# Zero products for TensorE in its idle places, a third bank for the first sample's in_proj, and a new order of issue

### What does this kernel compute?

```python
x = x + _L0_conv_ref(_gn(x), ...)   # attention, 6 heads, 1024 queries, 256 keys; q, k, v by 3x3 conv and 1x1 conv
x = x + _L1_conv_ref(_gn(x), ...)   # attention across channels, 8 heads
x = x + _L2_conv_ref(_gn(x), ...)   # Mamba: in_proj, conv over 3 steps, scan over 1024 steps, 192 channels x 16 states
x = x + _L3_conv_ref(_gn(x), ...)   # clustering: 4 regions, 16 centers, 8 heads

# the core of _L2_conv_ref
xz = xseq @ in_proj_w.T
xin, z = jnp.split(xz, 2, axis=-1)
...
dA = jnp.exp(dt_t[..., None] * A)
h = dA * h + (dt_t * u_t)[..., None] * B_t[:, None, :]
y = jnp.einsum('bdn,bn->bd', h, C_t)
```

### Which lines change?

`warm_pe` is a new piece, letter K, for TensorE alone: a bf16 product of a column of zeros, broadcast to 128 x 128 weights and 128 x 512 data, into the bank of the sums. Where a group of sums is open, it adds zeros to it; where none is, it starts and stops a group of its own, after the gate has read the last group. TensorE's order has 405 K: 32 ahead of the first piece, 10, 28, 10 and 7 between the first pieces of F, 15 behind the row maxima, 27 ahead of the first output projection, and 58 behind the last sample's scores, among others. Few lie between the first sample's end and the last sample's last block. In the first sample in_proj goes through three banks (`bank[0]`, `bank[1]`, `bk`) and no longer through `yb`, and waits of TensorE for them move. The orders of all engines are new; of them only TensorE's is shown here.

```diff
--- before.py
+++ after.py
 ORDER = {
     "pe": (
-        "FVFFFFFVFFFVFFFFFFFFFFFFFFFFFFAAAAFFAAAAFFAAAAFFAAAAFFAAAAFFAAAAFFFFFAAAAAAAAAAAAAAAAAAAAAAAAAAAAAAAAAAAAAAAAAAAVVAAVVAA"
-        "AAAAAVAAVAAVAVAVAVAAVAAVAAVVVVAAAVVAVVAAAAVVVVVVAVVVAVVVAAVVAVVAVVVAVVAAVVAAACCAAAAAAAAVCACYYACYAACYCYACYCAAAACCYYYFCVVY"
-        "FCVVYCYCYVFFFFFFFFFVCCYYVVVVCCVVFCYCFFFFFFFFFVCCYYYVCYYVVYCYCVVYCYVVCYCYCYAAVVVAAVVAAVVAAVVAAVVAAVVAAVCAVAVCAYCAAYYAAVVA"
-        "AVVCAVCYVCYYAACVYCVAYCAYACYACYACCYAAAYBABACAACAYACACAAYACYAYCYACYAACAYCAACBBAACYAYCYABBYYACBBYCAAYCYCYACBCYYCBCBAAAACCYY"
-        "YFYBFVVCBCBBVVBYCCFFFFFFFFFVVBCCYVVVVBCVYYVBCFBCYYFFFFFFFFFVBCCYYVBYYVVBYCBYBBVVCYVVCYCBAABCYAAVVVVAAVVVAAVVVAAVVAAVCVAA"
-        "VCVCAABBABABYCAAVVAAVVVAAVCBYCBYAAYCVVBCBYBACYBAYYCAYCYACYYYAAAACABACYCAAACBYCABYACYBAACACBYACYABBAACACYYYABBCYYACYYAACB"
-        "BAYCAYCAYCAACBCYYYACBYCCYBCAACAAYCYYYCVVBCVVYBBCBBCYYYVVBCCYVVVVBCVYYVBCCYYBCBYBCBYCVBVBVVBCYCYYVVCYVVBBCYCYCYVVVVVVVVVV"
-        "VVVCCVBVBVCBBCYYCVVVVCYVYVCYYCYYBCBVYVCBBBBYBBBBBCCYBBCYYCYCBBYCYBBCYCYCYCBYBCYBCYCYCYCBCYBCBCBBYBCYYBCYYCBYCBYBCYBCYBCY"
-        "BCYBCBYCYCBBCYYCCYYCCYYCBCBYCYCYBBCYYCBCYBCYBBYCBBYCBCYYCBYBYBBYBBBBBBBBBBBBBBBBBBBBBBBBBBBBBBBBBBBBBBB"),
+        "KKKKKKKKKKKKKKKKKKKKKKKKKKKKKKKKFVFKKKKKKKKKKFFFFVFFFVFFFFFFFFFFFFKKKKKKKKKKKKKKKKKKKKKKKKKKKKFFKKKKKKKKKKFFFFKKKKKKKAAA"
+        "AFFAAAAFFAAAAFFAAAAFFAAAAFFAAAAFFFFFAAKKKKKKKKKKKKKKKAAAAAAAAAAAAAAAAAAAAAAAAAAAAAKKKKAKKAAKKKKKKKKKAKKKKKKKKKKKKKKKKKKK"
+        "KKKKKKKKAAAAKKKKKAAKKKKAVVAAAVVAAAAAAVAAVAAVAVAVAVAAVAAVAKKKKKKKKAAVKKVVVAKKAKKAVVAVVAKKAAAVVVVVVAVVVAVVVAAVVAVVAVVVAVAA"
+        "VAKKKKAKKKKKKKAKKKKAAACCVVKKKKKKAKKKKKKKKKAKKKVAAACAYAKKAACYCYKKKAKKKKKKKKKKKKKKKKKKKKKKKKKKCAAAACCYYYFKKCVVYFCVVKKYCYCY"
+        "FFFFFFFFFCCVVYYCVCVVVYCVYVCFCYCFFFFFFFFFCCYVVCVVYYYYYCYVVCKKYCVVYCYCKKYVCAACVVAACVVCAAVVAAVVAACVVVAACVYCAAVVAAVYAACYYAAY"
+        "CVVAACVYAAVVCVCYAAYYCYYVCAYYVACYCAACYYACYYCKYBAABAKKKKCAKAYCAAACYACACAAACKAYAAACBABYCAYCYAYYAACABBCYYACBBYACYYAACCYYBCAY"
+        "BCYCBYCCAAAACYFBVVCFBBCBBYVVCBYYCBFFCFFVVCCFFVVVVCFFVFBVBYFBYYFFCFFFFCVFFVCFBVVYBYYBYYBVVBYYCYVVCKKYCBBKCVVVAACVCVKKKKKA"
+        "AVVVAACVVAAVVVAAVCVYAACVBAABYYCAAYBAAVVCAAVVVACVABAYYCYYABYVBVCBBBBAACCYYYCAYYABYAKKAKAKAACAKACBAYCAABACKABBCAYAACYYACYY"
+        "ACBBACYYAACYABBYCAYCABBYACAACYAYCAYCBAABCYYCABCYCYYCAACAAYCYYBVVCBBBBVVCYBYCBYCYVVCBYCVVVVCBYVCBYVCBYYCBYBCBBKKKYVVCVVCB"
+        "BVVCVVCYYVVCVCVVVCVVCVVCVVVYBVVBVBCYBYYYVCVVVCVBCVYCBYYYBBCBBYYVCVBYYYBBKKKKKKKKKKKKKKKKBBKKCKKKKCBBCYCYKKYCBBYCYYCBBYCY"
+        "CYCYCBYBCYBCYCYCKKYCKBCYBCBCBBYYBCYYCBYCBYCBYCBYBCYBCYBCYBBCYCKKYCKKBBCYYCKKKKCYCCCYYCYCYYCYBCBBYBCYCBYYCBYCBYBCBYBCYBYB"
+        "YBBBBBKKKKKKKKKKKKKBBBBKKKKKKKKKKKBBBKKKKKKKKKKKKBKKBBBBKKBBBBBBBBBBBBKKKKKKKKKKKKKKKKKKKKKKKKKKKKKKKKKKKKKKKKKKKKKKKKKK"
+        "KKKKKKKKBBBBBBBBBBKKBKKKKKBB"),
...
@@ -244,6 +248,7 @@
         half_lift = sb("half_lift", [128, 1])
         cubic_bias = sb("cubic_bias", [128, 1])
         ones = sb("ones", [128, C])
+        zero = sb("zero", [128, 1], BF16)
         bn = {n: sb("bn_" + n, [C, 6]) for n in ("q", "kv")}
         taps = sb("taps_q", [C, 9, C])
         kv_taps = sb("taps_kv", [C, 9])
@@ -350,8 +355,8 @@
         q_rests = [o_tile[0:C, 0:T], sim[0:C, :]]
         FIRST_PLACE = [((bk if s <= FIRST_IN_SCAN else w0[:, HT:T]), (bb if s == FIRST_IN_SCAN else w0), qparts[s == FIRST_IN_SCAN],
                         q_rests[s == FIRST_IN_SCAN]) for s in range(SAMPLES)]
-        spread = {"u0_0": bank[0], "u1_0": bank[1], "u0_1": yb[:, :], "dbc0": bank[0], "u1_1": bk[:, :], "dbc1": bank[1], "dt0": yb[:, :],
-                  "z0_0": bk[:, :], "z1_0": bank[0], "z0_1": bank[1], "z1_1": bk[:, :], "dt1": bank[0], "dt2": bank[1], "dt3": bank[0]}
+        spread = {"u0_0": bank[0], "u1_0": bank[1], "u0_1": bk[:, :], "dbc0": bank[0], "u1_1": bank[1], "dbc1": bk[:, :], "dt0": bank[0],
+                  "z0_0": bank[1], "z1_0": bk[:, :], "z0_1": bank[1], "z1_1": bk[:, :], "dt1": bank[0], "dt2": bank[1], "dt3": bank[0]}
         in_turn = {**{part: bank[j % 2] for j, part in enumerate(IN_PARTS)}, **{f"dbc{half}": bank[half] for half in range(2)},
                    **{f"dt{g}": bank[g % 2] for g in range(4)}}
         MID_PLACE = [spread if s == 0 else in_turn for s in range(SAMPLES)]
@@ -386,7 +391,7 @@
         dt_pe, abs_act, dt_act, cubic_dve = steps("dt_pe", DT_PE), steps("abs_act", ABS_ACT), steps("dt_act", DT_ACT), steps("cubic_dve", quarters("cubic"))
         log_act, log_dve, skip_act = steps("log_act", quarters("log")), steps("log_dve", quarters("log1p")), steps("skip_act", quarters("skip"))
         LATE_LOADS = 16 * (1 + len(setup_only))
-        MADE = 12
+        MADE = 13
         MADE_TAPS, MADE_DVE, LATE_DVE = 4, 6, 6
         MADE_ACT = 4
 
@@ -907,20 +912,20 @@
                 pe.wait_ge(md.dve.sem, md.dve.number(s, "res1"))
                 yield from project("u0_0")
                 yield from project("u1_0")
+                pe.wait_ge(pr.dve.sem, pr.dve.number(FIRST_IN_SCAN, "k_rest"))
+                pe.wait_ge(pr.act.sem, pr.act.number(FIRST_IN_SCAN, "v"))
                 yield from project("u0_1")
                 pe.wait_ge(in_act.sem, in_act.number(s, "u1_0"))
                 yield from ranks(0)
-                pe.wait_ge(pr.dve.sem, pr.dve.number(FIRST_IN_SCAN, "k_rest"))
-                pe.wait_ge(pr.act.sem, pr.act.number(FIRST_IN_SCAN, "v"))
                 yield from project("u1_1")
                 pe.wait_ge(in_act.sem, in_act.number(s, "u1_1"))
                 yield from ranks(1)
                 yield from steps_of_time(0, in_act, "u0_1")
                 yield from project("z0_0")
-                yield from project("z1_0", (dbc_act, "dbc0"))
-                yield from project("z0_1", (dbc_act, "dbc1"))
-                yield from project("z1_1", (in_act, "z0_0"))
-                yield from steps_of_time(1, in_act, "z1_0")
+                yield from project("z1_0", (dbc_act, "dbc1"))
+                yield from project("z0_1", (in_act, "z0_0"))
+                yield from project("z1_1", (in_act, "z1_0"))
+                yield from steps_of_time(1, cubic_dve, "cubic0")
                 yield from steps_of_time(2, in_act, "z0_1")
                 yield from steps_of_time(3, cubic_dve, "cubic1")
             else:
@@ -1628,6 +1633,17 @@
                 sp.dma_start(cx[n % CBUF][:, :], row).then_inc(c_loaded[n % CBUF], 16)
                 yield
 
+        sums = {"open": False, "closed": 0}
+
+        def warm_pe(pe):
+
+            while True:
+                if sums["closed"] and not sums["open"]:
+                    pe.wait_ge(ys.dve.sem, sums["closed"])
+                nc.tensor.matmul(yb[:, :], zero[:, 0:1].broadcast_to([128, 128]), zero[:, 0:1].broadcast_to([128, HT]),
+                                 start=not sums["open"], stop=not sums["open"])
+                yield
+
         def sum_pe(pe, s, p):
 
             for n in range(SLOTS):
@@ -1639,6 +1655,8 @@
                         pe.wait_ge(ys.dve.sem, ys.dve.number(s - 1, "gate3"))
                 pe.wait_ge(sc.pool.sem, sc.pool.number(s, (f"skip{n}" if n in GROUP_END else f"hc{n}")))
                 nc.tensor.matmul(yb[:, :], ident, hc[n % HCBUF][:, :], start=n in GROUP_START, stop=n in GROUP_END).then_inc(ys.pe.done(f"sum{n}"), 1)
+                sums["open"] = n not in GROUP_END
+                sums["closed"] += n in GROUP_END
                 yield
 
         def sum_dve(dve, s, p):
@@ -1779,16 +1797,17 @@
             for s in range(SAMPLES):
                 yield from sums(engine, s, s % 2)
 
-        def run(engine, name, first, second, late, mid, back, scan, sums):
+        def run(engine, name, first, second, late, mid, back, scan, add):
 
 
 
 
             loads = name == "sp"
             lanes = {"F": lane_f(engine, first), "A": lane_a(engine, second), "V": lane_v(engine, late, mid, loads), "B": lane_b(engine, back),
-                     "C": lane_c(engine, scan), "Y": lane_y(engine, sums)}
+                     "C": lane_c(engine, scan), "Y": lane_y(engine, add)}
+            idle = warm_pe(engine)
             for lane in ORDER[name]:
-                next(lanes[lane], None)
+                next(idle if lane == "K" else lanes[lane], None)
             assert all(next(steps_left, None) is None for steps_left in lanes.values())
 
         block = ctx.enter_context(nc.Block())
@@ -1807,7 +1826,7 @@
         @block.gpsimd
         def _(pool):
             for n, (ap, value) in enumerate(((eps[:, :], GN_EPS), (xpad[:, :], 0.0), (v[0][:, :, :, :], 1.0), (v[1][:, :, :, :], 1.0), (K[KQ:KQ + 3, :, :], 1.0),
-                                             (g_tile[:, 0:2], 0.0), (g3[C:C + 1, :], 1.0), (xp[C:C + 1, :], 1.0), (xT[:, :, C:C + 1], 1.0), (ones[:, :], 1.0),
+                                             (g_tile[:, 0:2], 0.0), (g3[C:C + 1, :], 1.0), (xp[C:C + 1, :], 1.0), (xT[:, :, C:C + 1], 1.0), (ones[:, :], 1.0), (zero[:, :], 0.0),
```

(34 more changed lines are left out.)

### Where does the old version spend its time?

How to read it: one execution, slowest core, us unless ns; L and a number is a source line. 1 busy time by engine, 2 the same in 40 slices (tenths; PEclk the granted TensorE clock), 3 DMA queues, 4 the chain that set the end, 5 groups by cost and what they waited for, 6 DMA issues and landing times.

```text
span 920.9 us, 7730 instructions; the slowest of 8 cores (902.6 to 920.9 us)
## 1 busy us (share of the span) xinstructions
PE 729.1 (79%) x2278; PEld 312.8 (34%) x2307; DVE 620.1 (67%) x993; ACT 467.6 (51%) x752; POOL 388.3 (42%) x352
## 2 busy tenths in 40 slices
PE   4777586957788698797998998989889778867554
PEld 2332133312243242232454543324434323323233
DVE  3254065026558688997678999996986598999432
ACT  2104513898433257866344698583447743443141
POOL 5250100014583323954653429564554375466101
PEclk9878857977799797896797998987989697979775
DMA  5041400121124614243126142533224233323000
GB/s 148 24 74 34 65 0 19 19 72 58 57 69 120 135 39 107 57 130 97 60 61 158 38 84 59 163 92 107 77 78 74 63 108 114 103 81 103 17 1 17
DMA packets 36642, 68.68 MB, mean 75 GB/s; under 512 B 3088, under 2 KB 5776, under 8 KB 36472
## 3 DMA queue, kind: packets, MB, share of 16 engines
q1 hardware_dynamic: 36600, 68.19, 28.8%
HBM read 60.43 MB, written 7.60 MB: 74 GB/s over the span
## 4 chain that ended last, share of the span: by engine, by line
PE 38%; DVE 32%; ACT 14%; issue 6%; DMA 4%; POOL 3%; another core or an unknown queue 2%; SPq 1%; DVEq 0%; POOLq 0%; ACTq 0%
DVE h L1589 14%; PE yb L1641 7%; DVE bb L1581 7%; PE v L879 3%; PE w L523 3%; DMA Q<-q_parts 2%; PE w L580 2%; PE bb L523 2%; DVE P L704 2%; ACT P L652 2%; PE w L611 2%; PE w L609 2%; PE w L552 2%; PE bb L1558 1%
## 5 line engine op out<-in xcount | busy, mean ns | idle before, releaser
L1607 POOL TENSOR_TENSOR hc<-h,cx 128x512 f32<-128x512 f32 x192 | 236.2, 1234 | 274.0 <-DVE h L1589 210.8
L1641 PE MATMUL yb<-hc,w_early 128*128 128x512 f32 x384 | 225.1, 689 | 30.1 <-POOL hc L1607 21.9
L1570 ACT ACTIVATE dA<-dt_first,neg_a 128x512 f32<-128x512 f32 x128 | 91.2, 719 | 129.4 <-DVE h L1589 128.9
L1589 DVE TENSOR_TENSOR_SCAN h<-dA,h,bb 128x512 f32<-128x512 f32 x96 | 122.4, 1275 | 10.1 <-ACT dA L1570 2.1
L1589 DVE TENSOR_TENSOR_SCAN h<-dA,bb 128x512 f32<-128x512 f32 x96 | 116.8, 1217 | 17.1 <-ACT dA L1570 10.4
L1641 PEld LDWEIGHTS yb<-hc,w_early 128*128 128x128 f32 x384 | 75.9, 214 | 94.2 <-POOL hc L1607 46.7
L1581 DVE TENSOR_TENSOR bb<-bb,dtu_first 128x512 f32<-128x512 f32 x128 | 87.4, 683 | 29.9 <-remote 24.0
L1558 PE MATMUL bb<-bcs,sel 128*128 128x512 bf16 x163 | 70.6, 439 | 26.7 <-DVE h L1589 25.3
L704 DVE TENSOR_REDUCE P<-w 128x2 f32<-128x512 f32 x84 | 53.9, 682 | 23.2 <-PE w L552 22.5
L1570 ACT ACTIVATE dA<-dt,neg_a 128x512 f32<-128x512 f32 x64 | 45.5, 718 | 36.6 <-DVE h L1589 36.4
L652 ACT ACTIVATE P<-w 128x512 f32<-128x512 f32 x80 | 47.6, 595 | 25.7 <-PE w L586 25.2
(11 more groups left out here) (415 smaller groups left out, 1196.8 us busy)
## 6 DMA issues: line engine op xcount, KB each, us to landing
cx<-c_rows SPq DMA_DIRECT2D x192, 256.0 KB
Q<-q_parts SPq DMA_DIRECT2D x24, 192.0 KB, 5.5
c_rows<-low SPq DMA_DIRECT2D x8, 256.0 KB, 5.1
q_parts<-P SPq DMA_DIRECT2D x9, 192.0 KB, 5.3
xin<-in_x SPq DMA_DIRECT2D x4, 384.0 KB, 6.6
out<-xc SPq DMA_DIRECT2D x4, 384.0 KB, 3.0
w_late<-in_late SPq DMA_DIRECT2D x1, 1513.5 KB, 10.1
K<-k_parts SPq DMA_DIRECT2D x24, 48.0 KB, 3.9
```

Of the source, the lines that this page charges most:

```text
L1570: nc.scalar.activation(dA[n % DBUF][:, :], dt[p][i2][:, columns(half)], ACT.Exp, scale=neg_a[:, k:k + 1]).then_inc(sc.act.done(f"decay{n}" ...
L1589: nc.vector.tensor_tensor_scan(state_window(n), dA[n % DBUF][:, :], product, carried(n) if half else 0.0, op0=ALU.mult, op1=ALU.add).then_ ...
L1607: nc.gpsimd.tensor_tensor(hc[n % HCBUF][:, :], state_window(n), cx[n % CBUF][:, :], ALU.mult).then_inc(sc.pool.done(f"hc{n}"), 1)
L1641: nc.tensor.matmul(yb[:, :], ident, hc[n % HCBUF][:, :], start=n in GROUP_START, stop=n in GROUP_END).then_inc(ys.pe.done(f"sum{n}"), 1)
```

### How long did it take before?

| what | value |
|---|---|
| time, median of 3 (range) | 918.56 us (918.26 to 922.33) |
| profiled execution: time; span of its slowest core, core 6 | 922.66 us; 920.9 us |
| spans of the 8 cores | 902.6 to 920.9 us |
| mean granted TensorE clock of the cores | 0.830 to 0.852 |
| busy: PE (matmul) / DVE (VectorE) / ACT (ScalarE) / POOL (GpSimd) | 79% / 67% / 51% / 42% |
| chain that ended last, by engine | PE 38%, DVE 32%, ACT 14%, issue 6%, DMA 4%, POOL 3% |

### What was predicted before the run?

The prediction took in-order TensorE, with 38% of the chain of waits and a clock that falls behind idle stretches, as the bound. It summed 918.6 - 15 - 8.5 - 1 + 1 = 895 us and predicted 896, range 882 to 914.

### Did it help?

The kernel now needs 3.7% less time.

The changed kernel takes 885.95 us (median of 4, 883.67 to 899.23) against 918.41 us before: a ratio of 0.9634 with a 95% interval of 0.9588 to 0.968. It is faster by 3.7%, or some 33 us. The medians and ranges in this text hold all executions; the ratios leave out those in which a whole die ran disturbed.

The account below looks back on a forecast made before the run.

Parts of the forecast that it names:

- 15 us from TensorE's clock in the first sample: Up to 250 us: a warmer TensorE shortens the second sample's convolution, output projections and other work, together about 15 us.
- 8.5 us from the clock in the last block: Behind 860 us: TensorE's 30 us of work at clock 0.64 would need 19; less fixed latency, 8 to 9 gained.
- 1 us from the middle: Between 250 and 860 us: little to warm, the new order may give or take a few us; 1 us gained.
- 1 us lost at the head: At the start: 32 products delay the first group norm 6 to 8 us; a first convolution faster by 6 repays that.
- The products of zeros hold the clock up: In TensorE's waits of 3 to 13 us: zero products fill them, so what follows should run at 2.4 GHz.
- The strongest way to slower: Throughout: zeros do not hold the clock, each product takes 0.43 us and overfills waits; about 945 us; chance of slower 0.08.
- Three banks for in_proj: In the first sample's in_proj: three banks change nothing on the path.

### Why was the prediction right, and where two terms were not?

The prediction said 896 us with a range of 882 to 914. The kernel took 885.95 us, 3.7% less than before (ratio 0.9634, interval 0.9588 to 0.968). It had reckoned 15 us from TensorE's clock in the first sample, 8.5 us from the clock in the last block, 1 us from the middle, and 1 us lost at the head. To measure these, one profiled execution of each kernel was cut at the end of the second sample's first residual and at the end of the last gate of the scan. By the mean of the 8 cores the three parts took 244.9, 605.6 and 61.9 us before, and 231.6, 587.5 and 58.7 us after.

That the time fell in the range was partly luck. The mechanism that the change is named for was right, but more than half of the gain came from the middle, which had been priced at 1 us, and the last block gave 5 us less than its term. With 18.1 us for the middle and the other terms as they stood, the sum would have been 918.6 - 15 - 8.5 - 18.1 + 1 = 878.0 us, below the range.

**The main cause.** The gain has two, and neither contains the other. With every zero product taken out and the new orders of issue kept, the kernel took 907.72 us (ratio 0.9873, 0.981 to 0.9935), and the middle of its profiled execution was 587.5 us long, as in the full change, against 605.6 before. With the old orders kept and 292 products put where these have their own waits, it took 902.22 us (ratio 0.981, 0.9767 to 0.9853), with the first part shorter by 10.7 us and the last block by 6.1. The two ratios multiply to 0.9685; the full change measured 0.9634, and the intervals allow for the difference. The largest single part is the middle's 18 us, which the new order brings without any product.

The size of that part is known less well than its sign. The execution of the order alone that was profiled took 900.71 us and is the fastest of four, the others taking 907.46 to 910.09. But in the five kernels with the new order that were cut in this way the middle took 587.5 to 592.5 us, whatever products they had, and in the three with the old one 601.8 to 609.0. The gap between the two groups, 9 us or more, is wider than the 5 us by which the middle differed within the first.

**The products of zeros hold the clock up: right.** The granted clock up to the second sample's residual went from 0.77 to 0.95, and in the last block from 0.65 to 0.95; at 0.5 it is 1.2 GHz, at 1.0 2.4 GHz. Behind a wait now filled with products, a pair of projection instructions takes 1.07 us where it took 1.99. The products run back to back at 0.222 us each (58 in 12.86 us), and the granted clock of that stretch is 1.00. The Trainium skill, in "TensorE: Matmul & The Clock Gate", section "Wait — 56ns, not 53.3ns?", gives 215.7 ns from start to start for 512 columns at the full clock and 426.7 ns at half; by that rule these ran at the full clock, and the trace agrees.

**15 us in the first sample, 1 us lost at the head: right in size.** Measured: 13.3 us for both together, of which the order alone gives 1.9. With 32 products ahead of the first group norm it came at 15.73 us and not at 8.44, and the second sample's convolution started at 52.29 us against 51.99, so the delay was all but made up, as had been said. But it was not these 32 that made it up. With them left out and all others kept, that convolution started at 49.70 us and the kernel took 880.7 us (ratio 0.9587, 0.9529 to 0.9644): 10 products behind the first group norm warm the first convolution by themselves. The prediction had not counted those 10, and had so taken the 32 for the price of a warm start.

**8.5 us in the last block: the sum's term was too large.** It measured 3.2 us. The clock's share was nearly right: the 105 products took 8.5 us off the last block where only they were added to the new order (65.8 to 57.3 us), 7.1 in the full change (65.8 to 58.7) and 6.1 with the old order. What was missing is that the new order makes this block 3.9 us longer (61.9 to 65.8 us with no products at all). The trace shows why. The third sample's last write of `xc` now comes behind the last gate, and VectorE waits for its store before it can write `xc` for the last sample: 3.1 us for `DMA out<-xc`, on each core of the kernel with the order alone, and 3.1 to 4.8 us in the full change. In the kernel before no core has this wait. The store ran there while VectorE waited 3.11 us for the last sums, ahead of the gate and so in the middle. So some of what the middle gains, up to 3.9 of its 18.1 us, is only moved into the last block.

**In the middle there is little to warm, the order may give or take a few us, 1 us of gain: this is the step that failed.** The middle gained 18.1 us, more than half of the total. That there was little for the products to do there was right: with the 63 products of the middle left out the kernel took 886.69 us (ratio 0.9642), the same as with them. The order was what had no price. The rows read were TensorE's clock and idle time, and they do not show what the new order takes away, which is waiting on VectorE's side. VectorE's waits in the middle, on the slowest core of the kernel before (us in total, times, longest):

```profile
DVE bb L1581 <- remote: 24.0, 6, 7.3
DVE P L704 <- PE w L552: 12.3, 10, 3.6
DVE bb L1581 <- PE bb L1558: 11.9, 9, 5.3
DVE y L1649 <- PE yb L1641: 11.0, 5, 4.8
DVE xin L724 <- PE w L611: 10.2, 3, 4.4
```

With the new orders and no product of zeros:

```profile
DVE bb L1582 <- PE bb L1559: 13.3, 11, 6.1
DVE h L1590 <- POOL hc L1608: 8.3, 3, 5.9
DVE tn L1455 <- ACT sim L1379: 4.9, 1, 4.9
...
DVE y L1663 <- PE yb L1653: 3.6, 4, 1.9
DVE xin L725 <- PE w L612: 3.5, 3, 1.9
DVE o L691 <- ACT P L632: 3.4, 1, 3.4
DVE bb L1582 <- POOL dt L1201: 3.3, 1, 3.3
...
DVE P L705 <- PE w L553: 2.0, 3, 1.0
```

Before, VectorE waited 24.0 + 11.9 us ahead of the scan's products (line 1581; the releaser of the first is not resolved by the trace), 12.3 for scores to reduce, 11.0 for the sums and 10.2 for the output projection. With the new orders alone these are 13.3 + 3.3 us ahead of the scan's products, 2.0 for the scores, 3.6 for the sums and 3.5 for the projection. New waiting takes some of it back: 8.3 us for GpSimd, where it was 1.3, and 4.9 and 3.4 us for ScalarE. VectorE's idle time in the middle falls from 105.7 to 588.00 - 513.61 = 74.4 us. These are the slowest cores of the two executions, whose middles differ by 24.7 us; the mean over the cores is 18.1.

**How much of the middle is the clock?** At most a part. The clock of the middle was 0.87 before and 0.92 with the new orders and no product. TensorE's idle time there hardly changes (89.0 and 86.8 us on these cores), so why the clock is higher is not shown. With the old order and products at both ends the middle's clock was 0.90 and its length 601.8 us. With the new order and products in the last block alone it was 0.89 on the slowest core and 592.5 us. At about the same clock the new order is shorter by 9 us. With all 405 products in the old orders the middle's clock was 0.90 too, and it took 609.0 us, longer than before. The rest of the order's 18 us may be fewer waits or the higher clock that comes with them, which these runs don't part.

**The strongest way to slower: did not happen, but a relative of it did.** It was that zeros would not hold the clock. They do. But all 405 products carried into the old orders ahead of the same pieces brought nothing: 918.3 us, ratio 0.9996 (0.9963 to 1.003), with a clock of 0.91. One of them waited 4.67 us for VectorE, a wait that only this kernel needs, and a block of 26 stood ahead of work that was ready, behind which VectorE had waited 6.00 us.

**Three banks for in_proj: not measured alone.** They keep in_proj out of the bank of the sums, which the products write. No kernel changed them without the order or the products, so that they change nothing on the path remains argued.

### What carries over to other kernels?

Filler products on an in-order engine are worth their gain only in that engine's own waits and at its own lengths: 292 of them gave 1.9% where each group fitted a wait, and 405 carried over by position gave nothing. When a change makes an order anew, price the stage that is bound by other engines too, from the waits of the engine that is busiest there; here that stage held more of the gain than the part the change was named for. Where a run is cut into parts, look for waits that have only crossed the cut, as the wait for the store of `xc` did here. And take part of a warm-up away before adding more: 10 products did for the first convolution what 42 did.

### What did the runs show of the hardware?

- Products of zeros by zeros, with weights and data broadcast from one bf16 column, hold TensorE's granted clock: 1.00 over a stretch of 12.80 us that held nothing else, and the f32 work behind them took 1.99 us, where behind an idle wait of the same length it took 3.73.
- The mean clock is a poor stand-in for time. The kernel with all products in the old order had a clock of 0.91 and took as long as the one with 0.84; the new order without products had 0.86 and took 1.3% less.
- Behind 10 products that took 4.15 us (0.415 us each) the first convolution took 3.60 us for 8 instructions, where it took 6.53 us without products. The profile's granted clock reads 1.00 over both stretches, so that early in the program it was the durations that told the two levels apart.
